# Seven shared PSUM banks, four buffer sets at both ends, and a first query group in halves

### What does this kernel compute?

```python
x = _layernorm(x + windowed_attention(x))            # windows of 128, each sees itself and the one before
q = k = rope(x); q, k, v = q @ Wq.T + bq, k @ Wk.T + bk, x @ Wv.T + bv   # 16 heads of 16
attn = softmax(causal(q @ k.T / 4))                  # 2048 x 2048 for each head and sequence
x1 = _layer_norm(x + (attn @ v) @ out_proj_w.T + out_proj_b, ln1_w, ln1_b)
gates = softmax(x1 @ gate_w.T + gate_b)              # 8 experts, the two best are taken
moe = sum over the two best of gate * (x1 @ expert_w[e].T + expert_b[e])
x = _layernorm(x + _layer_norm(x1 + moe, ln2_w, ln2_b))
```

### What does the change do?

All seven banks beside that of `pv` form one pool. `plan()` gives each filling step the bank that its simulation sees free first, with at most three held by `mx`, three by `st` and four by the stages; the semaphores now count by bank. The first four tiles and the last four have four sets of buffers each, which lie in parts of `pbuf`, `ks` and others that are not in use then. The first query group is worked in two halves of two tiles (eight short jobs in place of four), k and q are stacked with semaphores for each pair of tiles, so that its first half needs two tiles alone. For the first four tiles the splitting of q and k (`r_split`) moves from GpSimd to VectorE. The rows of ones in the stack are set in two transfers. The simulation gets a time for the transfers by their size, a start-up of 100 ns for TensorE, and some other durations, so the order changes everywhere. The core of the diff:

```diff
...
+ORDER = (0, 1, 2, 3, 4, 5, 6, 7)
+HALVED = (0,)
+LATE = [GT * s + u for s in ORDER for u in range(GT)]
+JOBS = [(s, hg, j0, GT // (1 + (s in HALVED))) for s in ORDER for j0 in ((0, GT // 2) if s in HALVED else (0,))
+        for hg in range(H // HJ)]
+NJ = len(JOBS)
...
+def mx_at(J, i):
+
+    s, hg, j0, nj = JOBS[J]
+    c, j, h = i // (nj * HJ), j0 + i // HJ % nj, i % HJ
+    return c, j, h, (j + 1) * P if c == s % GB else GQ
...
+def st_tiles(J, kb):
+
+    s, hg, j0, nj = JOBS[J]
+    return max(j0, kb - first_diag(J)), j0 + nj
...
 def early_set(T):
 
-    return T % 2 if T < LEAD else 0
+    return T if T < LEAD else 0
 
 
 def early_prior(T):
 
-    return T - 2 if T <= LEAD else T - 1
+    return -1 if T < LEAD else 0 if T == LEAD else T - 1
 
 
 def early_count(T):
 
-    return T // 2 + 1 if T < LEAD else T - 1
+    return 1 if T < LEAD else T - LEAD + 2
 
 
 def late_set(T):
-    return T % 2 if T >= TAIL else 0
+    return max(T - TAIL, 0)
+
+
+def late_prior(T):
+    return T - 1 if T <= TAIL else -1
 
 
 def late_count(T):
-    return T + 1 if T <= TAIL else (T - TAIL) // 2 + (1 if T % 2 else TAIL + 1)
-
-
-def late_prior(T):
-    return T - 2 if T > TAIL + 1 else -1 if T == TAIL + 1 else T - 1
-
-
-def bank_of(name, T):
-
-
-    if name[0] == "a":
-        return "da"[early_set(T)]
-    if name[0] == "r":
-        return "pq"[early_set(T)] if T < LEAD else "d"
-    if name[0] in "df":
-        return "dapq"[T - TAIL] if T >= TAIL else "d"
-    return {"nm_T": "d", "o_T": "d", "w_m": "p", "w_o": "q"}[name]
+    return T + 1 if T <= TAIL else 1
+
+
+
+
+BANKS = 7
+SHARE = {"mx": 3, "st": 3, "stage": 4}
...
+KBYTES = {"load_x": 256, "load_qk": 512, "load_out": 256, "load_in": 768, "load_b0": 128, "load_b1": 128, "load_b2": 640,
+          "load_moe": 300, "load_ew": 2048, "st0": 128, "vstore": 136, "pst": 384, "d_load": 128, "g_load": 128,
+          "g_store": 128, **{f"{'qk'[x[0]]}st{k % 3}": 64 * x[2] for k, x in enumerate(STACKS)}, **{f"vload{c}": 136 for c in range(GB)}}
+SETTLE = {"PE": 200, "ACT": 150, "DVE": 150, "POOL": 120, "SP": 1700}
...
-        add("a_o", T, "PE", 860, ("a_yc", T), ("w_oc", 0))
+        add("a_o", T, "PE", 860, ("a_yc", T), ("a_xb", T), ("w_oc", 0))
...
-        add("r_split", T, "POOL", 3600, ("r_qkf", T), ("pst", o))
+        add("r_split", T, *(("DVE", 2700) if T < LEAD else ("POOL", 3600)), ("r_qkf", T), ("pst", o))
         add("pst", T, "SP", 500, ("r_split", T))
-        for k in range(len(STACKS)):
-            add(f"stack{k}", T, "SP", 400, ("pst", T), ("pv_end", GT * (T // GT - 1) - 1))
-
-        last_job = GT * (T // GT) + GT - 1
-        alt = [("st0", NT - 1), ("r_vst", NT - 1), ("pst", NT - 1)] if T == TAIL + 1 else []
-        add("d_load", T, "SP", 450, ("st0", T), ("d_res", l), *alt)
+        for k in range(3):
+            s, L = T // GT, LATE.index(T)
+            add(f"kst{k}", T, "SP", 400, ("pst", T), *[("ones_later", 0)] * (T >= LEAD),
+                *[("pv_end", last_job(GB - 1))] * (s > GB))
+            add(f"qst{k}", L, "SP", 400, ("pst", T), *[("pv_end", last_job(L // GT - 2))] * (L >= 2 * GT))
...
+def kind_of(step):
+    return step[0] if step[0] in SHARE else "stage"
...
-    bank_at = {b: 0.0 for b in "adpq"}
-    held = set()
+    free = [(0.0, b) for b in range(BANKS)]
+    taken = {kind: 0 for kind in SHARE}
+    uses, count = {}, [0] * BANKS
+    wires = 0.0
...
-                    b = bank_of(step[0], step[1])
-                    if b in held:
+                    kind = kind_of(step)
+                    if not free or taken[kind] == SHARE[kind]:
                         continue
-                    start = max(start, bank_at[b])
+                    start = max(start, min(free)[0])
                 key = start, rows[step][2], step
                 if best is None or key < best:
                     best = key
         start, _, step = best
         engine, ns, _, _ = rows[step]
         open_steps[engine].remove(step)
-        clock[engine] = start + ns
+
+        start += 100 * (engine == "PE" and start > clock["PE"] + 50)
+        clock[engine] = done = start + ns
+        if engine == "SP":
+            wires = done = max(wires, done) + 5 * KBYTES.get(step[0], 4)
         out.append(step)
         if step[0] in EMPTIES:
-            held.add(bank_of(step[0], step[1]))
+            b = min(free)[1]
+            free.remove(min(free))
+            taken[kind_of(step)] += 1
+            count[b] += 1
+            uses[step] = b, count[b]
         if step[0] in EMPTIED_FOR:
-            b = bank_of(EMPTIED_FOR[step[0]], step[1])
-            held.discard(b)
-            bank_at[b] = start + ns + SETTLE[engine]
+            filler = EMPTIED_FOR[step[0]], *step[1:]
+            free.append((done + SETTLE[engine], uses[filler][0]))
+            taken[kind_of(filler)] -= 1
...
+        early_room = [pbuf[:, :, :].rearrange("p a b -> p (a b)"),
+                      ks[:, GT * H * P:2 * GT * H * P].bitcast(F32), ks[:, 2 * GT * H * P:3 * GT * H * P].bitcast(F32)]
...
-        mxbank, stbank, obank = bank[0:MXB], bank[MXB:MXB + STB], bank[6]
-        kept = {"a": bank[5], "d": bank[7], "p": bank[0], "q": bank[1]}
-
-        def ps(name, T):
-            return kept[bank_of(name, T)]
-
-        nmbank = kept["d"][0:NPART * HJ, 0:GQ // 2].bitcast(BF16)
-
-
-        filled = {b: sem(f"filled_{b}") for b in "adpq"}
-        emptied = {b: sem(f"emptied_{b}") for b in "adpq"}
-
-        def fill(name, T):
-            b, n = use[name, T]
+        obank = bank[BANKS]
+
+        def ps(*step):
+            return bank[use[step][0]]
...
-                    if g < 2:
-                        pe.wait_ge(emptied["pq"[g]], mx_uses["pq"[g]])
+                    s, hg, j0, nj = JOBS[J]
+                    pos = place(J)
+                    c, j, h, width = mx_at(J, i)
+                    diag = c == s % GB
                     if i == 0 and hg == 0:
-                        pe.wait_ge(stack_loaded[s % 2], 16 * len(STACKS) * GT * (s // 2 + 1))
-                    if g >= MXB:
-                        pe.wait_ge(mx_used, g - MXB + 1)
...
```

More of the change, by code:

```diff
@@ L42, with place @@
 TAIL = NT - GT
[L45 to L58, removed]
+ORDER = (0, 1, 2, 3, 4, 5, 6, 7)
[4 more added lines that the diff above has]
+NJ = len(JOBS)
+def place(J):
+    return ORDER.index(JOBS[J][0])
@@ L61, in key_tiles, with first_diag, keys_groups, mx_units @@
+def first_diag(J):
+    return GT * (JOBS[J][0] % GB)
 def key_tiles(J):
-    return GT * keys_groups(J)
+    s, hg, j0, nj = JOBS[J]
+    return first_diag(J) + j0 + nj
 def key_tiles_before(J):
     return sum(key_tiles(x) for x in range(J))
+def keys_groups(J):
+    return JOBS[J][0] % GB + 1
+def mx_units(J):
+    return HJ * JOBS[J][3] * keys_groups(J)
+def mx_before(J):
+    return sum(mx_units(x) for x in range(J))
+def mx_at(J, i):
+    s, hg, j0, nj = JOBS[J]
+    c, j, h = i // (nj * HJ), j0 + i // HJ % nj, i % HJ
+    return c, j, h, (j + 1) * P if c == s % GB else GQ
@@ L69, in loads_before, with st_units, st_before, last_job @@
+def st_units(J):
+    return HJ * key_tiles(J)
+def st_before(J):
+    return sum(st_units(x) for x in range(J))
+def st_tiles(J, kb):
+    s, hg, j0, nj = JOBS[J]
+    return max(j0, kb - first_diag(J)), j0 + nj
 def loads_before(J, c):
-    return sum(1 for x in range(J) if keys_groups(x) > c)
+    return sum(1 for x in range(J) if key_tiles(x) > GT * c)
+def last_job(place_, u=GT - 1):
+    return max((J for J in range(NJ) if place(J) == place_ and JOBS[J][2] <= u < JOBS[J][2] + JOBS[J][3]), default=-1)
@@ L125, in add @@
     def add(name, T, engine, ns, *before):
[L126 removed]
+        turn = {"a": -1.0, "d": 5.0, "f": 6.0, "g": 7.0, "w": -2.0}.get(name[0], 0.0) - (name[:4] == "load")
+        if name[0] not in "dfg":
+            turn += -5
         rows[name, T] = engine, ns, T + turn + sum(x[0][0] == name[0] and x[1] == T for x in rows) / 32, \
@@ L132, in stage_steps @@
         add(name, 0, "SP", 1600 if name == "load_moe" else 500,
-            *[("stack5", GT - 1)] * (name in late_loads), *[("w_o", 0)] * (name == "load_ew"))
+            *[("kst2", GT - 1)] * (name in late_loads), *[("w_o", 0)] * (name == "load_ew"))
         rows[name, 0] = *rows[name, 0][:2], -6.99 + k / 8, rows[name, 0][3]
     add("ones", 0, "SP", 500, ("w_rows", 0))
+    add("ones_later", 0, "SP", 500, ("w_rows", 0), *[(x, GT - 1) for x in ("st0", "pst", "vstore", "kst2", "qst2")])
     add("w_rows", 0, "DVE", 1500)
@@ L225, in stage_steps @@
         add("f_es", T, "POOL", 700, ("f_e3a", T))
-        add("g_load", T, "SP", 450, ("st0", T), ("g_store", l), *alt)
+        add("g_load", T, "SP", 450, ("st0", tile), ("g_store", l), *alt)
         add("g_xb", T, "POOL", 700, ("g_load", T), ("load_b2", 0))
@@ L245, in job_steps @@
     rows = {}
+    turn = [GT * place(J) + GT * (J - last_job(place(J)) - 1) / sum(place(x) == place(J) for x in range(NJ)) + GT
+            for J in range(NJ)] + [GT * NG]
```

(176 more changed lines are left out.)

284 lines of the change are left out of this document (143 added, 141 removed).

### What did one profiled run look like?

One profiled execution on the slowest core, in us unless ns is written; L12 is line 12 of the kernel. 1 busy time (PEld: TensorE's weight loads), 2 busy tenths in 40 slices (PEclk: granted clock), 3 DMA queues, 4 the chain that ended last, 5 costly groups with the idle time before them and its releaser, 6 DMA issues.

```text
span 1624.3 us, 27068 instructions
## 1 busy us (share of the span) xinstructions
PE 1506.0 (93%) x9168; PEld 770.9 (47%) x9168; DVE 1074.4 (66%) x2692; ACT 816.4 (50%) x1859; POOL 436.5 (27%) x718
## 2 busy tenths in 40 slices
PE   8689999999999899999999999999999989989776
PEld 7566555545445444455554554445444334333132
DVE  3366667777778767687546776596777777767034
ACT  3135454545655364665664555435545536447621
POOL 5542433233222232222222333242321112110014
PEclk9989999999999999999999999899999989899888
DMA  4733321131111311110141311122120000010000
GB/s 133 215 104 81 100 74 41 41 96 37 46 35 48 86 30 52 41 41 22 35 112 42 80 54 44 44 59 58 48 60 25 18 17 19 20 28 11 5 7 20
DMA packets 142229, 86.30 MB, mean 53 GB/s; under 512 B 105291, under 2 KB 135251, under 8 KB 141836
## 3 DMA queue, kind: packets, MB, share of 16 engines
q1 hardware_dynamic: 142092, 84.57, 19.6%
HBM read 58.48 MB, written 25.43 MB: 52 GB/s over the span
## 4 chain that ended last, share of the span: by engine, by line
PE 75%; DVE 8%; DMA 5%; issue 4%; SPq 4%; ACT 3%; POOL 2%; POOLq 0%; DVEq 0%; ACTq 0%
PE bank L1310 14%; PE bank L1198 14%; PE bank L1179 14%; PE bank L1151 11%; PE bank L1268 4%; DVE mxs L903 3%; SPq L652 2%; PE bank L1229 2%; PE bank L1288 2%; PE bank L1246 2%; DMA parts_scratch<-parts 2%; PE bank L1182 1%; DMA qs<-eb_nmT 1%; PE bank L1254 1%; PE bank L1155 1%
## 5 line engine op out<-in xcount | busy, mean ns | idle before, releaser
L903 DVE TENSOR_REDUCE mxs<-bank 128x1 f32<-128x512 f32 (+3 forms) x1280 | 732.9, 600 | 208.3 <-PE bank L1155 103.1
L819 ACT ACTIVATE pbuf<-bank 128x512 f32<-128x512 f32 (+3 forms) x1280 | 613.2, 537 | 386.9 <-PE bank L1198 192.4
L1151 PE MATMUL bank<-ks,qs 96*128 96x512 bf16 (+3 forms) x1280 | 440.7, 356 | 30.6 <-DVE mxs L903 24.2
L1179 PE MATMUL bank<-qs,ks 99*128 99x512 bf16 (+3 forms) x1280 | 445.3, 358 | 17.5 <-DMA qs<-eb_nmT 12.1
L1198 PE MATMUL bank<-pbuf,vcur 128*17 128x512 f32 (+3 forms) x2560 | 268.1, 537 | 2.0 <-ACT pbuf L819 0.9
L1310 PE MATMUL bank<-ew,x1T 128*128 128x512 f32 x480 | 241.3, 626 | 3.5 <-DVE acc L1086 1.5
L1179 PEld LDWEIGHTS bank<-qs,ks 99*128 99x128 bf16 x1280 | 126.6, 100 | 209.8 <-ACT pbuf L819 103.0
L1151 PEld LDWEIGHTS bank<-ks,qs 96*128 96x128 bf16 x1280 | 126.4, 99 | 172.2 <-DVE mxs L903 94.3
L1310 PEld LDWEIGHTS bank<-ew,x1T 128*128 128x128 f32 x480 | 88.5, 197 | 89.3 <-issue 68.4
L1198 PEld LDWEIGHTS bank<-pbuf,vcur 128*17 128x17 f32 x2560 | 59.3, 97 | 141.6 <-issue 118.2
L1182 PE MATMUL bank<-idb,maskb 128*128 128x128 bf16 x512 | 111.4, 220 | 0.0
(11 more groups left out here) (192 smaller groups left out, 1696.2 us busy)
## 6 DMA issues: line engine op xcount, KB each, us to landing
parts_scratch<-parts SPq DMA_DIRECT2D x30, 384.0 KB, 3.2
vcur<-v_scratch SPq DMA_DIRECT2D x80, 136.0 KB, 2.4
xw<-windows SPq DMA_DIRECT2D x30, 256.0 KB, 2.9
qs<-parts_scratch SPq DMA_DIRECT2D x32, 192.0 KB, 3.0
ks<-parts_scratch SPq DMA_DIRECT2D x32, 192.0 KB, 3.3
qs<-parts_scratch SPq DMA_DIRECT2D x32, 128.0 KB, 3.0
ks<-parts_scratch SPq DMA_DIRECT2D x32, 128.0 KB, 3.2
v_scratch<-vst SPq DMA_DIRECT2D x30, 136.0 KB, 2.3
```

The costliest lines, as they stand in the source:

```text
L819: nc.scalar.activation(pbuf[:, i % PB, r0:GQ], stbank[(base + i) % STB][:, r0:GQ], ACT.Exp)\
L903: v.reduce_max(mxs[:, j * HJ + h, c:c + 1], mxbank[g % MXB][:, 0:width], AX_X).then_inc(mx_used, 1)
L1151: last = mm(bk[:, 0:width].rearrange("p (n t) -> p n t", t=P), qs5[0:KR, s % QRING, j, head, :], ks5[0:KR, kslot, 0:width // P, head, :], ...
L1179: last = mm(bk[:, r0:GQ].rearrange("p (n t) -> p n t", t=P), ks5[0:KR + NPART, kslot, kb % GT, head, :], qs5[0:KR + NPART, s % QRING, r0 / ...
```

### How fast was the old version?

| | before |
|---|---|
| median of 3 runs | 1620.46 us (1619.27 to 1622.67) |
| the profiled execution | 1626.05 us |
| its span in the profile | 1624.3 us |
| mean granted clock of TensorE | 0.962 |
| TensorE matmuls busy | 1506.0 us (93%) |
| VectorE busy | 1074.4 us (66%) |
| ScalarE busy | 816.4 us (50%) |
| GpSimd busy | 436.5 us (27%) |
| score matmuls L1151 and L1179, busy | 440.7 and 445.3 us |
| product with v, L1198, busy | 268.1 us |
| expert matmuls L1310, busy | 241.3 us |

### What did the forecast say?

The prediction took TensorE as the bound, busy 1506.0 of 1624.3 us. Its terms, 12 + 2 + 7 + 2 = 23 us, taken from 1620.5 us gave about 1598 us, range 1576 to 1619 us.

### What happened to the run time?

The kernel now needs 4.6% less time.

| | before | after |
|---|---|---|
| median | 1621.57 us (1619.27 to 1625.48, 4 runs) | 1547.04 us (1543.63 to 1549.67, 4 runs) |
| ratio | | 0.9537, 95% interval 0.9507 to 0.9567 |
| span of the profiled execution | 1624.3 us | 1547.9 us |
| mean granted clock | 0.962 | 0.974 |
| TensorE matmuls busy | 1506.0 us | 1455.6 us |

The kernel is 74.5 us faster, three times what was forecast. TensorE lost 26 us of idle time, and 50 us of *busy* time, although it does the same work in 96 matmuls more (9264, before 9168), since the halves split some of them.

The account below looks back on a forecast made before the run.

Parts of the forecast that it names:

- the middle: From 400 to 800 us: the 24.2 us score wait for reductions largely stays, other stages overlap a little more; 2 us gained.
- the two ends: Start and tail of the kernel, the only places said to have TensorE idle time in bulk.
- The start: From 40 to 100 us: four buffer sets and eight short jobs win back 12 of 17.7 us idle.
- 2 us of clock: From 40 to 100 us, where two of three slices had a low granted clock: 2 us gained.
- The tail: After the last context copy: first pair's experts cover the second pair's small steps, 7 us gained; last 10 us stay.
- The way to the other side: Late readers in shared banks double the 24.2 us wait, halves add round trips: middle loses 30 us, 1628 us; slower 0.16.

### Why was the prediction wrong?

The step that failed is the middle: the prediction counted 2 us for it, since it took TensorE's listed idle time, 118 us, and its slow clock for all there is to win, and found that idle time in bulk only at the two ends. The middle gave about 66 us: with the pool and the simulation's new durations alone, and two buffer sets and a whole first group as before, the time fell from 1624.0 to 1558.3 us. The main cause is that the small stages, which had one PSUM bank between them, may now hold up to four of seven. With one bank for them put back in the middle, and the scores sharing the other six, the kernel took 1629.9 us, and the whole gain is gone.

**What bounds the kernel.** The prediction read the middle as 96% busy and so as nearly full. A 512-column score matmul is drawn 0.38 us long in the profile, while the next one can start 0.22 us after it. Two stretches of TensorE in the kernel before, the first a dense one (start us, us, engine, line, operation, tiles, shapes, count, idle before):

```profile
605.21 0.38 PE L1151 MATMUL bank<-ks,qs 96*128 96x512 bf16 x1
605.43 0.38 PE L1179 MATMUL bank<-qs,ks 99*128 99x512 bf16 x1
605.65 0.38 PE L1151 MATMUL bank<-ks,qs 96*128 96x512 bf16 x1
```

```profile
1206.90 0.38 PE L1151 MATMUL bank<-ks,qs 96*128 96x512 bf16 x1
1207.16 0.88 PE L1179 MATMUL bank<-qs,ks 99*128 99x512 bf16 x2
1207.88 0.38 PE L1151 MATMUL bank<-ks,qs 96*128 96x512 bf16 x1
1208.14 0.39 PE L1179 MATMUL bank<-qs,ks 99*128 99x512 bf16 x1
1208.68 0.39 PE L1151 MATMUL bank<-ks,qs 96*128 96x512 bf16 x1
```

In the first, starts lie 0.22 us apart. In the second two distances are 0.26 us, and the last is 0.54 us (1208.14 to 1208.68), with no releaser named. Of the 0.32 us lost there against 0.22, about half is booked as busy, since the matmul before is drawn 0.39 us long, and the other 0.15 us is idle time too short to be listed. A start that is late by 0.16 us or less costs time and shows as none. So 96% busy in the middle did not mean that 4% was all there was. Of the 76.4 us by which the span of the profiled execution fell (1624.3 to 1547.9 us), idle time is 26.0 us and busy time 50.4 us, at almost the same work. The matmuls themselves are drawn hardly shorter, count times mean duration of every group summed: 3617 us before, 3596 us after. So, by this estimate, at least some 30 of the 50.4 us are starts that lie closer together. Another part is the granted clock: missing full-clock time was (1 - 0.962) x 1624.3 = 61.7 us and is (1 - 0.974) x 1547.9 = 40.2 us, so at most 21.5 us, and that may go with fewer pauses: before, the stretch from 60 to 80 us had a granted clock of 1.00 (2.4 GHz) with 6.4 us idle in it, and the 20 us behind it a mean of 0.74, a good half of them at the lower level of 1.2 GHz.

**The middle, forecast as 2 us, about 66 us by the runs.** The prediction took the 24.2 us in which score matmuls wait for the reductions as what the pool might win, and wrote them off because scores still hold three banks at most; for the other stages it allowed "a little more" overlap. It is the other way round: the stages' overlap is the gain. In the kernel before, all stages of all tiles, the maxima's transpose and the context's transpose shared one bank in the middle: a stage step could go to TensorE only after ScalarE or VectorE had read the step before it. The stages are what TensorE does while scores wait for their readers, and one bank lets them through too slowly: by 1060 us, with attention equally far, 272 of 512 expert matmuls were done before and 320 after. This is the main cause of the outcome, and it is shown: with separate banks for row maxima, transposed scores and stages put back in the middle of the kernel after, and everything else of the change kept, the time is 1626.6 us, ratio 1.0014, none of the 74.5 us left; with the pool alone put into the kernel before it is 1583.5 us; with the stages alone freed it is 1595.8 us; with the scores alone freed (six banks between them, one for the stages), and the wait for the reductions cut to 3.9 us, 1629.9 us. The stages' banks are thus worth 31 us while the scores are tied, and 83 us (1629.9 to 1547.0) while the scores share. The Trainium skill, "Perfetto Trace Analysis", section Matmuls, says that independent groups of matmuls should go round different PSUM banks, so that the reading of one overlaps the matmuls of the next. These runs agree for the stages (1626.6 us with one bank, 1595.8 us with any of the seven), while spreading the scores alone gained nothing (1629.9 us).

**The durations of the simulation,** which the prediction gave no term of their own. Alone they are nothing (1625.3 us), beside the pool they are worth 25 us (1583.5 to 1558.3 us). The wait that moved with them is that for the input windows, 25.8 us with the pool alone and 6.0 us with the new durations; that the durations gain by placing these loads sooner is the likely reason, but which of them does it was not tried.

**The start, forecast as 12 us and 2 us of clock.** Score matmuls do begin 14 us sooner (55.5 us, before 69.5), and idle time from 40 to 100 us fell by 5.8 us, not 12. But the first group ends later (last product with v at 176 us, before 162), and nothing of it arrives at the end: with the pool and the durations but two buffer sets and a whole first group, the last product with v starts at 1483 us, with four sets and the halves at 1484 us; with separate banks for the scores and the stages it starts at 1551 us without the four sets and the halves, and at 1558 us with them. So this term too was wrong, and measured about 0.

**The tail, forecast as 7 us.** Right in mechanism and near in size: 8.3 us, 72.2 to 63.9 us from the last attention copy to the end, and with the pool and the durations but two buffer sets it is still 73 us. The prediction said that the 10 us behind the last expert matmul stay; they became 12.7 us (1535.2 to 1547.9). The four sets are not the reason, as with the pool and the durations but two sets they are 12.5 us (1543.9 to 1556.4).

**The way to the other side,** a late reader in a shared bank that holds up the scores behind it and doubles their 24.2 us wait, and more round trips of the maxima, with 30 us lost. It didn't appear: the scores' wait for reductions fell from 24.2 to 3.4 us, and the `mx` matmuls' listed waits for stages' readers are 0.7 us in all (0.5 and 0.2 us). The wait for the maxima's transfer rose from 12.1 to 18.4 us, but it is 17.1 us without the halves too.

**What stays open.** With the stages free already, some 49 us (1595.8 to 1547.0) come only when the scores too are free of fixed banks. That can be a better planned order, or a bank that has been free the longest and so forgives a late reader at run time. The order as such seems the smaller part: run by itself, with the same durations, `plan()` ends its simulation at 1615.0 us with separate banks in the middle, 1584.8 us with the stages alone freed and 1575.8 us in the kernel after. The first step is 30 us, as on the chip (31 us); the second is 9 us, where the chip has 49. And of the 41.5 us between the two profiled spans (1589.4 and 1547.9 us) 35.3 us are busy time of TensorE (1490.9 and 1455.6 us), which would fit many short late starts. But no run keeps the order and changes the banks alone, so this is argued and not shown. Stages that may take any bank can also hold one of the three that the scores are tied to; what that costs was not measured.

### What carries over to other kernels?

Where one engine is filled by two kinds of work, count the buffers of the filler, not only of the main stream: one bank for all the small stages cost 31 us here with the scores in fixed banks and 83 us with the scores sharing theirs, and no row of waits came near that. A busy share in the nineties on TensorE is no proof of a full engine; look at the distance between starts against the shortest such distance of the same shape. And a planned order, its durations and its buffers are worth testing together: the same durations were worth nothing with fixed banks (1625.3 us, beside 1624.0 us) and 25 us with the pool (1583.5 to 1558.3 us).

### What did the runs show that was not expected?

A wait can be removed for nothing. The `mx` matmuls waited 24.2 us for the reductions before, 3.9 us in the kernel where scores shared six banks (1629.9 us, no faster), and 27.4 us in the kernel with free stages (1595.8 us, 1.7% faster). The busy time of TensorE fell by 50.4 us without less work: a start that comes late, but still before the drawn end of the matmul ahead of it, is booked as busy.
